# New label orders for a four-chunk software pipeline, with own orders for fill and drain, on one Trainium2 core

## Chip, cores and metric

One core of one Trainium2 chip runs the whole program; one execution of it is what is timed, in device microseconds (us). Lower is better. Engines are named as the profile names them: PE (TensorE matmul), PEld (its weight loads), DVE (VectorE), ACT (ScalarE), POOL (GpSimd), SP (SyncE, which here only issues DMAs).

## What is computed

The input is 4 sequences of 2048 tokens with 256 channels, in float32. Cut to what matters here:

```python
x = x + layernorm(attn(layernorm(x)))
x = x + layernorm(ffn(layernorm(x)))

# attn: time mix, then channel mix, each with a spiking recurrence (lif) over time
k, v = xk @ Wk, xv @ Wv
sr = sigmoid(xr @ Wr)
y = sr * wkv(w_decay, u_first, k, v) @ Wo
k2 = square(relu(xk2 @ fWk))
y2 = sigmoid(xr2 @ fWr) * (k2 @ fWv)

# ffn: 8 heads of 32 channels, 16 small experts each (32 -> 128 -> 32), best 2 mixed
t = (x @ Wm + bm).reshape(-1, 32)
w = softmax(t @ expert_emb)
eo = gelu(t @ W1[e] + b1[e]) @ W2[e] + b2[e]
out = (top2(w) * eo).sum() @ Wo + bo
```

`xk`, `xv`, `xr` are mixes of the normalised input with itself one token earlier. `wkv` and `lif` are recurrences along time. All 16 experts are computed for every head, and the routing weights, zero for all but two, select.

## The kernel before

**Chunks and parts.** Time is cut into 16 chunks of 128 tokens (4 sequences side by side, so 512 columns). Work on a chunk has four parts: `mix(n)`, the time mix; `channel(m)`, the channel mix with projection and routing; `experts(m)`, the 16 experts for 4 pairs of heads; `tail(m)`, the output projection and the last layernorm. Part follows part for a chunk, and one turn of a loop works on four chunks at once: `mix(n)`, `channel(n-1)`, `experts(n-2)`, `tail(n-3)`. Turns n = 3 to 15 are a hardware loop of 13 passes. Around it six steps are written out: the first step with `mix(0)` alone, fill 1 with `mix(1)` and `channel(0)`, fill 2 with `mix(2)`, `channel(1)`, `experts(0)`; then drain 1 with `channel(15)`, `experts(14)`, `tail(13)`, drain 2 with `experts(15)`, `tail(14)`, and `tail(15)` alone.

**The order.** Each part is, for each engine, a Python generator that yields a label ahead of each piece of work. `run(order, *parts)` walks a list of labels and lets the part that stands at this label emit its piece. One list for all five engines, `MERGED`, sets how the parts are laced; a part's own pieces keep their sequence. An engine issues its instructions in that sequence and waits on semaphores, so a piece that waits holds up all that stands behind it on its engine. Before, fill and drain steps walk the same `MERGED` and skip labels of parts that are absent.

**Labels that the text speaks of.** In `experts` there are 64 small turns `i`: `l{i}` (PE, 2 matmuls into one of two PSUM buffers `hp`), `e{i}` (ACT, one Gelu of 128x1024 from `hp` into `g`); after every 4 of them `y{u}` (PE, 8 matmuls from `g` into `rp`) and `c{u}` (DVE, `rp` plus bias times routing weights into `cw`), for which `w{u}` (SP) loads the weights. `y{u}` waits for `c{u-1}`. `q0` and `q1` (PE) sum eight `cw` tiles each into `rp`, and `cb0`, `cb1` (ACT) copy that out; `q0` waits for `c7`, and `y8` for `cb0`. In `mix`: `k`, `v`, `r` and their second halves `k_`, `v_`, `r_` (PE projections into the shared PSUM tile `mp`), `ke`, `ve`, `re` (ACT reads them out; `re` is the tanh for the sigmoid of r), `o` and `dl` (DVE, running maximum and its difference), `ex` (ACT, four exponentials), `pq`, `nm`, `y` (DVE; `pq` two scans, `y` begins with a reciprocal of 128x1024), `u`, `u_` (PE), `li`, `ft`, `fl` (spikes). In `channel`: `d2`, `mx2` (DVE), `r2`, `f0` to `f3`, `kv` to `kv3` (PE), `g0` to `g3` (ACT), `gt`, `li2`, `ap3`, `ap4`, `fl2` (DVE), `t4`, `pj`, `lg`, `wT` (PE), `yt`, `th`, `ra`, `wc` (ACT), `rb`, `rc`, `rd` (DVE routing), `sp0`, `ws`, `sp1` (SP: the projected heads are spread over partitions, the routing weights written out).

**Shared PSUM.** `mp` has two banks; `take_mp` makes the PE wait until the last user's result in a bank has been read.

**Weights.** `prepare_b` on the DVE scales and splits weights between the first step and fill 1: one block of 15 instructions.

Line numbers below are those of the kernel before. The functions in question follow.

Of the kernel before, what the change touches and what calls it, by code (L numbers as in the profile page):

```python
# [37 lines left out]
MERGED = """l0 l1 d2 e0 q1 l2 e1 l3 w0 xl cb1 e2 e3 out mx2 l4 l5 r2 z r2_ e4 y0 e5 l6 rr e6 c0 l7 f0 f0_ e7 l8 l9 y1 g0 w1
c1 f1 e8 l10 e9 e10 l11 f1_ st0 e11 sm0 l12 g1 e12 l13 y2 l14 f2 e13 l15 w2 e14 f2_ e15 l16 c2 ap0 g2 e16 s0 s1
l17 n5 w3 t1 y3 at l18 xb d1 ct e17 f3 e18 w4 c3 l19 f3_ e19 l20 l21 e20 y4 g3 mxk e21 l22 k e22 l23 e23 k_ w5  # L40
l24 ke mxv e24 c4 mxr l25 y5 o e25 s2 w6 l26 fz st kv s3 c5 l27 e26 l28 kv1 e27 e28 l29 kv2 kv3 y6 l30 gt dl c6
e29 li2 xf l31 e30 w7 v l32 e31 e32 v_ l33 y7 e33 c7 ap3 ve l34 l35 e34 ap4 r e35 r_ l36 re q0 ex l37 cb0 e36 y8
pq e37 l38 w8 l39 c8 e38 ft2 l40 e39 e40 w9 l41 e41 nm y9 l42 c9 e42 l43 e43 l44 l45 y10 w10 w11 e44 l46 fl2 e45
l47 e46 t4 e47 l48 c10 e48 y xs l49 yt e49 y11 pj pj_ th c11 tl0 tl1 l50 sm1 l51 w12 e50 l52 e51 e52 l53 y12 e53
l54 c12 lg l55 sp0 e54 w13 e55 l56 ra u l57 e56 rb e57 y13 l58 rc c13 e58 w14 l59 rd l60 e59 e60 l61 y14 wT e61
l62 w15 wc ws c14 l63 u_ e62 e63 li y15 ft c15 fl sp1""".split()
# [1134 lines left out]
```

## Time and profile before

| | |
|---|---|
| three runs | 2452.49 to 2453.7 us, median 2453.38 |
| profiled execution, own time | 2450.57 us |
| span in its profile | 2448.8 us |
| PE busy | 2152.3 us (88%) |
| ACT busy | 1471.7 us (60%) |
| DVE busy | 1398.3 us (57%) |
| POOL busy | 237.9 us (10%) |
| DMA queue q1, share of 16 engines | 31.3% |
| granted PE clock, mean | 0.961 |

The span runs from the first to the last instruction. A busy share is an average over six steps and a loop of different make-up, so it is read by step: the windows view gives busy time of each engine in a stretch and the granted clock there (1.00 is 2.4 GHz, 0.50 is 1.2 GHz). In the timeline view a row's last bracket is how long the engine had sat idle ahead of it and what ended that. A matmul in float32 shows as two records, so four of them stand as x8.

### The profile page before, as it was taken

Reading aid. Unit: us, or ns where it says so; the run is one execution under the profiler, and the core shown is the slowest. Engines: PE = TensorE matmul, PEld = TensorE weight load, DVE = VectorE, ACT = ScalarE, POOL = GpSimd, SP = SyncE. Lnnn points to the kernel's source line nnn. Section 1 sums busy time; section 2 is a strip of 40 time slices with the busy share of each in tenths; the row PEclk is TensorE's granted clock in tenths of the full one; section 3 lists DMA queues with packets and bytes.
Section 4 is the critical chain, followed back from the end, with each engine's and each line's share of the span. In section 5 each row is a group of like instructions: output and inputs, shape, how many; then the busy total and the mean of one; then the engine's idle time right before and its main releaser. Section 6 shows DMA issues by size and latency. Waiting matters only on the chain. (4 is left out here: it accounts for less than half of the span.)

```text
span 2448.8 us, 32156 instructions
## 1 busy us (share of the span) xinstructions
PE 2152.3 (88%) x9824; PEld 951.2 (39%) x9824; DVE 1398.3 (57%) x1892; ACT 1471.7 (60%) x1518; POOL 237.9 (10%) x397
## 2 busy tenths in 40 slices
PE   2567999898999989899998989999898999989886
PEld 1223344343434434343443434344343444434332
DVE  4554565747556474756657475664747556472422
ACT  1114665766666676766666566656766665675664
POOL 2101001010100101010010101001010100101000
PEclk8687999999999999999999999999999999999999
DMA  4002242333324232332423233232323323232442
GB/s 97 9 28 82 69 115 86 96 90 93 110 79 112 80 98 87 103 101 84 110 74 99 86 103 99 86 102 83 96 89 97 105 80 105 86 94 83 112 125 69
DMA packets 119720, 220.44 MB, mean 90 GB/s; under 512 B 34496, under 2 KB 64064, under 8 KB 119616
## 3 DMA queue, kind: packets, MB, share of 16 engines
q1 hardware_dynamic: 119616, 219.42, 31.3%
q14 instruction: 84, 0.69, 0.1%
q8 instruction: 20, 0.33, 0.1%
HBM read 164.79 MB, written 20.97 MB: 76 GB/s over the span
## 5 line engine op out<-in xcount | busy, mean ns | idle before, releaser
L547 ACT ACTIVATE g<-hp,b1t 128x1024 f32<-128x1024 f32 x1024 | 1083.4, 1114 | 568.7 <-PE hp L1095 566.2
L1095 PE MATMUL hp<-ts,w1s 128*128 128x512 f32 x2048 | 745.6, 468 | 97.6 <-ACT g L547 97.5
L942 DVE SCALAR_TENSOR_TENSOR cw<-rp,b2t,wbs 128x1024 f32<-128x1024 f32 x256 | 328.2, 1282 | 430.0 <-PE rp L1109 404.2
L1109 PE MATMUL rp<-g,w 128*32 128x512 f32 x4096 | 516.1, 623 | 56.5 <-DVE cw L942 25.5
L1095 PEld LDWEIGHTS hp<-ts,w1s 128*128 128x128 f32 x2048 | 350.4, 191 | 531.3 <-ACT g L547 296.2
L1009 PE MATMUL mp<-c,fwk 128*128 128x512 f32 x512 | 243.8, 605 | 8.0 <-ACT AT L473 4.5
L1109 PEld LDWEIGHTS rp<-g,w 128*32 128x32 f32 x4096 | 110.1, 111 | 331.2 <-issue 258.9
L1049 PE MATMUL mp<-c,fwv 128*128 128x512 f32 x512 | 227.2, 592 | 1.2 <-ACT s L489 1.2
L438 POOL TENSOR_TENSOR c<-c 128x1024 f32<-128x1024 f32 x64 | 120.7, 1895 | 240.1 <-ACT c L520 237.7
L1049 PEld LDWEIGHTS mp<-c,fwv 128*128 128x128 f32 x512 | 97.0, 190 | 106.4 <-issue 102.5
L1009 PEld LDWEIGHTS mp<-c,fwk 128*128 128x128 f32 x512 | 95.2, 191 | 108.0 <-issue 86.8
L1085 PE MATMUL rp<-cw,stack 128*32 128x512 f32 x1024 | 116.5, 595 | 5.0 <-DVE cw L942 5.0
L849 DVE COPY c<-last_v 128x8 f32<-128x8 f32 x16 | 2.8, 176 | 192.1 <-PE mp L1049 192.1
L801 DVE RECIPROCAL s<-s 128x1024 f32<-128x1024 f32 x16 | 104.7, 6544 | 0.1
L520 ACT ACTIVATE c<-mp 128x1024 f32<-128x1024 f32 x64 | 65.5, 1023 | 57.0 <-PE mp L1009 55.1
L1009 PE MATMUL mp<-s,wo 128*128 128x512 f32 x128 | 68.3, 661 | 34.3 <-DVE last_y L810 24.6
L393 POOL TENSOR_TENSOR tiny_a<-mv_a,eps 128x4 f32<-128x4 f32 x16 | 3.2, 201 | 954.8 <-DVE mv_a L622 954.8
L418 POOL TENSOR_TENSOR tiny_c<-rs,one 128x4 f32<-128x4 f32 x16 | 3.2, 201 | 800.4 <-DVE last_v L871 800.3
L1009 PE MATMUL mp<-c,fwr 128*128 128x512 f32 x128 | 62.0, 629 | 17.9 <-DVE c L842 17.7
L765 DVE SCALAR_TENSOR_TENSOR s<-s,vecs,AT 128x512 f32<-128x512 f32 x96 | 69.1, 776 | 0.1
L509 ACT ACTIVATE c<-mp 128x1024 f32<-128x1024 f32 x16 | 16.4, 1024 | 86.2 <-PE mp L1009 86.2
L1009 PE MATMUL mp<-s,wk 128*128 128x512 f32 x128 | 62.6, 616 | 4.9 <-DVE s L765 3.6
(158 smaller groups left out, 2010.4 us busy)
## 6 DMA issues: line engine op xcount, KB each, us to landing
wbs<-wd SPq DMA_DIRECT2D x1024, 128.0 KB, 2.6
ts<-c SPq DMA_DIRECT2D x512, 64.0 KB, 2.0
xt<-in_L_attn_x SPq DMA_DIRECT2D x16, 512.0 KB, 4.8
c<-in_L_attn_x SPq DMA_DIRECT2D x16, 512.0 KB, 4.4
xps<-c SPq DMA_DIRECT2D x16, 512.0 KB, 3.7
...
```

Of the source, the lines that this page charges most:

```text
L438: pl.tensor_tensor(kk[r], kk[r], kk[r], ALU.mult).then_inc(s["sq"], 1)
L509: sc.activation(TH2, mseg, ACT.Tanh, scale=0.5).then_inc(s["er2"], 1)
L520: sc.activation(kk[r], mp[:, :, :], ACT.Relu).then_inc(s["relu"], 1)
L547: sc.activation(g[:, i % GS], hp[i % 2][:, :, :], ACT.Gelu, bias=b1t[:, e:e + 1]).then_inc(s["g_ok"], 1)
L765: q.did(ve.scalar_tensor_tensor(blk(dst, k), blk(D, k), vec(m, k), before(blk(AT, k)), ALU.mult, ALU.add))
L801: q.did(ve.reciprocal(DEN, DEN))
L942: ve.scalar_tensor_tensor(cw[:, u % CW], rp[:, :, :], b2t[:, gg:gg + 1], wbs[:, i], ALU.add, ALU.mult).then_inc(s["c_ok"], 1)
L1009: t = te.matmul(mp[:, m, :], w[:, k, c:c + P], rhs[:, k, :], start=k == 0, stop=k == nk - 1)
L1049: t = te.matmul(mp[:, h, :], fwv[:, k, h * P:(h + 1) * P], kk[r][:, k % 2, :], start=k == 0, stop=k == FB - 1)
L1085: t = te.matmul(rp[HD * r:HD * r + HD, c, :], stack[:, :], cw[:, (r // 2) * NG + gg, r % 2, :], start=gg == 0, stop=gg == NG - 1)
L1095: t = te.matmul(hp[i % 2][:, h, :], w1s[:, e, :], ts[:, 2 * q + h, :], start=True, stop=True)
L1109: t = te.matmul(rp[HD * j:HD * j + HD, i, :], w2[:, EG * gg + j, :], g[:, (EG * u + j) % GS, i, :], start=True, stop=True)
```

## The change

- `MERGED` is a new list of the same pieces. `re` moves between two halves of the exponentials: `ex` now emits the first two (which give `A2` and `F`), then comes `re`, then `ex2` with the other two.
- Fill and drain steps get lists of their own: `FIRST`, `FILL1`, `FILL2`, `DRAIN1`, `DRAIN2`, and the last tail uses `TAIL`.
- `prepare_b` becomes a part with three pieces, `pb0`, `pb1`, `pb2`, laced into `FIRST`.
- Ahead of the loop the PE waits once until both `mp` banks have been read.

```diff
+FIRST = """xl st0 sm0 ap0 t1 at ct d1 mxk mxv mxr pb0 k k_ ke v v_ ve o dl pb1 ex r r_ re ex2 pq nm y pb2 u u_ li ft sm1 fl""".split()
...
-            run(MERGED, mix(0, first=True))
-            prepare_b()
-            run(MERGED, mix(1), channel(0, first=True))
-            run(MERGED, mix(2), channel(1), experts(0))
+            run(FIRST, mix(0, first=True), prepare_b())
+            run(FILL1, mix(1), channel(0, first=True))
+            run(FILL2, mix(2), channel(1), experts(0))
             with dve.Fori(3, NCH) as n:
                 run(MERGED, mix(n), channel(n - 1), experts(n - 2), tail(n - 3))
-            run(MERGED, channel(NCH - 1), experts(NCH - 2), tail(NCH - 3))
-            run(MERGED, experts(NCH - 1), tail(NCH - 2))
-            run(MERGED, tail(NCH - 1))
+            run(DRAIN1, channel(NCH - 1), experts(NCH - 2), tail(NCH - 3))
+            run(DRAIN2, experts(NCH - 1), tail(NCH - 2))
+            run(TAIL, tail(NCH - 1))
...
+                yield "ex"
+                x = Steps(act, s["act_wkv"], n, 4)
+                act.wait_ge(s["wkv"], n * WKV + 6)
+                x.did(sc.activation(cols(A2), DL, ACT.Exp))
+                x.did(sc.activation(F, DL, ACT.Exp, scale=-1.0))
                 yield "re"
                 act.wait_ge(s["k_ps"], n * 3 + 3)
                 q.did(sc.activation(TH, mseg, ACT.Tanh, scale=0.5))
                 q.end()
-                yield "ex"
-                q = Steps(act, s["act_wkv"], n, 4)
-                act.wait_ge(s["wkv"], n * WKV + 6)
-                q.did(sc.activation(cols(A2), DL, ACT.Exp))
-                q.did(sc.activation(F, DL, ACT.Exp, scale=-1.0))
+                yield "ex2"
                 for k in range(KB):
-                    q.did(sc.activation(blk(E_, k), blk(DL, k), ACT.Exp, bias=uw[:, k:k + 1], scale=-1.0))
+                    x.did(sc.activation(blk(E_, k), blk(DL, k), ACT.Exp, bias=uw[:, k:k + 1], scale=-1.0))
...
             def prepare_b():
                 p = Steps(dve, s["wpre"], 0, WPRE_B, WPRE_A)
+                yield "pb0"
                 dve.wait_ge(s["w_b"], B_LOADS * 16)
...
+                yield "pb1"
+                p.settle()
+                for r in (1, 3):
+                    q = slice(HD * r, HD * r + HD)
+                    p.did(ve.tensor_tensor(w1s[q, :, :], w1raw[q, :, :], w1s[q, :, :].bitcast(F32), ALU.subtract))
+                yield "pb2"
                 p.did(ve.memset(embs[:, :, :], 0.0))
...
+            for bank in range(2):
+                take_mp(None, 0, bank)
             with pe.Fori(3, NCH) as n:
```

**Place 1: the DVE in `mix(0)`.** The rows run from the time-mix products (before L765) to the difference `dl` and the step `pq`. Before:

```order
L765 SCALAR_TENSOR_TENSOR s<-s,vecs,AT 128x512 x6
L772 COPY s<-s 128x8
L774 SCALAR_TENSOR_TENSOR O<-decay,s 128x1032
L778 SCALAR_TENSOR_TENSOR s<-O,wneg,s 128x512 x2
L780 COPY PS<-PS 128x8
L781 COPY QS<-QS 128x8
L785 TENSOR_SCALAR A<-A 128x8x128
```

Now:

```order
L800 SCALAR_TENSOR_TENSOR s<-s,vecs,AT 128x512 x6
L623 TENSOR_SCALAR fwv<-fwv 128x2048
L626 CAST w1s<-g 128x2048
L627 TENSOR_REDUCE mean_w<-fo 128x2
L628 TENSOR_REDUCE mean_w<-bo_b 128x1
L807 COPY s<-s 128x8
L809 SCALAR_TENSOR_TENSOR O<-decay,s 128x1032
L813 SCALAR_TENSOR_TENSOR s<-O,wneg,s 128x512 x2
L815 COPY PS<-PS 128x8
L816 COPY QS<-QS 128x8
L633 TENSOR_TENSOR w1s<-g,w1s 32x2048 x2
L820 TENSOR_SCALAR A<-A 128x8x128
```

The four instructions of `pb0` stand ahead of `o`, the two subtractions of `pb1` ahead of `pq`; the rest (`pb2`) stands between the end of `y` and `li`.

**Place 2: the PE in fill 1.** The rows run from the first `f` projections to the projection `wm`. Before:

```order
L1009 MATMUL mp<-c,fwk 128x512 x12
L996 MATMUL mp<-ident,s 128x128 x8
L1009 MATMUL mp<-c,fwk 128x512 x4
L1009 MATMUL mp<-s,wk 128x512 x4
L1049 MATMUL mp<-c,fwv 128x512 x16
L1009 MATMUL mp<-s,wv 128x512 x4
L1009 MATMUL mp<-s,wr 128x512 x4
L1055 MATMUL mp<-ident,mx 1x128
```

Now:

```order
L1043 MATMUL mp<-c,fwk 128x512 x12
L1030 MATMUL mp<-ident,s 128x128 x8
L1043 MATMUL mp<-c,fwk 128x512 x4
L1083 MATMUL mp<-c,fwv 128x512 x16
L1043 MATMUL mp<-s,wk 128x512 x4
L1043 MATMUL mp<-s,wv 128x512 x4
L1089 MATMUL mp<-ident,mx 1x128
L1043 MATMUL mp<-s,wr 128x512 x4
```

`kv` (weights `fwv`) now stands ahead of `k` (weights `wk`), and `ft2` ahead of `r`.

**Place 3: the loop's turn, ACT around `cb0` and DVE around `y`.** On ACT, L547 is a Gelu, L495 the tanh `re`, L500 to L503 the exponentials, L553 the copy `cb0`. Before:

```order
L547 ACTIVATE g<-hp,b1t 128x1024
L495 ACTIVATE s<-mp 128x1024
L499 ISA
L500 ACT_TABLE_LOAD
L500 ACTIVATE A<-s 128x8x128
L501 ACTIVATE s<-s 128x1024
L503 ACTIVATE s<-s,uw 128x512 x2
```

Now:

```order
L578 ACTIVATE g<-hp,b1t 128x1024
L524 ISA
L525 ACT_TABLE_LOAD
L525 ACTIVATE A<-s 128x8x128
L526 ACTIVATE s<-s 128x1024
L529 ACTIVATE s<-mp 128x1024
L533 ACTIVATE s<-s,uw 128x512 x2
```

The table load and two exponentials stand ahead of the tanh, two behind it; `cb0` still follows all of them. On DVE, L942 is a `c` piece, L801 the reciprocal of `y`, L880 `tl0` and `tl1`. Before:

```order
L942 SCALAR_TENSOR_TENSOR cw<-rp,b2t,wbs 128x1024
L801 RECIPROCAL s<-s 128x1024
L803 SCALAR_TENSOR_TENSOR s<-s 128x1024
L81 REGISTER_ALU
L805 TENSOR_TENSOR s<-s 128x8x128
L806 COPY s<-last_y 128x8
L81 REGISTER_ALU
L808 SCALAR_TENSOR_TENSOR s<-half,s 128x1032
L81 REGISTER_ALU
L810 COPY last_y<-s 128x8
```

Now:

```order
L833 TENSOR_TENSOR s<-s,PS 128x1024
L110 REGISTER_ALU
L970 REGISTER_ALU
L977 SCALAR_TENSOR_TENSOR cw<-rp,b2t,wbs 128x1024
L836 RECIPROCAL s<-s 128x1024
L838 SCALAR_TENSOR_TENSOR s<-s 128x1024
L110 REGISTER_ALU
L840 TENSOR_TENSOR s<-s 128x8x128
L841 COPY s<-last_y 128x8
L110 REGISTER_ALU
L843 SCALAR_TENSOR_TENSOR s<-half,s 128x1032
```

Before, the `c` ahead of the reciprocal is `c10` and the one behind `y` is `c11`; now they are `c9` and `c10`, and `fl2` has moved from between `c9` and `c10` to ahead of `c7`.

## Rows read from the trace of the kernel before

**Rows 1.** Windows: fill 1, fill 2, loop, drain 1; PE, PEld, DVE, ACT, POOL busy, PEclk, DMA.

```profile
88.88:204.24 115.36, 71.56 (x155) 31.72 (x155) 60.68 (x87) 21.96 (x28) 13.07 (x20) 0.77 0.10 26
204.24:346.72 142.48, 130.70 (x586) 56.41 (x590) 82.14 (x104) 92.50 (x95) 13.03 (x20) 0.95 0.31 87
346.72:2202.68 1855.96, 1721.43 (x7990) 766.48 (x7986) 1128.85 (x1522) 1199.64 (x1235) 185.74 (x286) 0.98 0.33 94
2202.68:2332.00 129.32, 117.79 (x557) 51.00 (x549) 48.06 (x70) 78.18 (x78) 8.74 (x6) 0.96 0.34 97
```

**Rows 2.** Timeline, DVE, first step and weights: start, duration, instruction, idle before.

```profile
35.53 0.18 DVE L772 COPY s<-s 128x8 f32<-128x8 f32 x1 [4.94 <-ACT s L489]
...
46.36 0.69 DVE L785 TENSOR_SCALAR A<-A 128x1024 f32<-128x1024 f32 x1 [6.70 <-ACT A L500]
...
75.31 1.23 DVE L816 TENSOR_SCALAR_CACHE_REDUCE s<-mp 128x1024 f32<-128x1024 f32 x1 [6.62 <-PE mp L1009]
...
79.32 1.23 DVE L591 TENSOR_SCALAR fwv<-fwv 128x2048 f32<-128x2048 f32 x1
...
85.65 2.28 DVE L604 TENSOR_TENSOR w1s<-g,w1s 32x2048 fp32r<-32x2048 f32 x1
...
88.88 1.23 DVE L833 TENSOR_TENSOR c<-AT 128x1024 f32<-128x1024 f32 x1
```

**Rows 3.** Timeline, PE (two rows), then DVE (four), fill 1.

```profile
123.91 3.67 PE L1009 MATMUL mp<-s,wk 128*128 128x512 f32 x8 [1.26 <-ACT c L520]
128.78 13.97 PE L1049 MATMUL mp<-c,fwv 128*128 128x512 f32 x32 [1.19 <-ACT s L489]
...
142.88 0.17 DVE L849 COPY c<-last_v 128x8 f32<-128x8 f32 x1 [11.63 <-PE mp L1049]
...
155.04 0.69 DVE L785 TENSOR_SCALAR A<-A 128x1024 f32<-128x1024 f32 x1 [3.07 <-ACT A L500]
...
183.97 0.69 DVE L893 TENSOR_REDUCE rsm<-mp 128x32 f32<-128x512 f32 x1 [3.11 <-PE mp L1068]
...
200.65 1.23 DVE L816 TENSOR_SCALAR_CACHE_REDUCE s<-mp 128x1024 f32<-128x1024 f32 x1 [5.83 <-PE mp L1009]
```

**Rows 4.** Windows: one turn of the loop, up to the end of `kv3` and from there.

```profile
1769.90:1840.00 70.10, 69.37 (x296) 32.78 (x298) 30.75 (x53) 41.40 (x43) 11.82 (x13) 1.00 0.28 86
1840.00:1912.70 72.70, 63.06 (x322) 26.14 (x322) 55.85 (x64) 50.86 (x52) 2.47 (x9) 0.95 0.37 101
```

**Rows 5.** Timeline, the same turn: PE `q0` and `y8`, ACT `re` to Gelu 36.

```profile
1854.14 3.64 PE L1085 MATMUL rp<-cw,stack 128*32 128x512 f32 x32
...
1860.24 1.92 PE L1109 MATMUL rp<-g,w 128*32 128x512 f32 x16 [1.81 <-ACT comb L553]
...
1853.77 1.02 ACT L495 ACTIVATE s<-mp 128x1024 f32<-128x1024 f32 x1 [1.77 <-PE mp L1009]
...
1858.10 1.32 ACT L503 ACTIVATE s<-s,uw 128x512 f32<-128x512 f32 x2
1859.60 0.59 ACT L553 COPY comb<-rp 128x512 f32<-128x512 f32 x1 [0.18 <-ACT s L503]
1860.20 1.28 ACT L547 ACT_TABLE_LOAD   x1
1861.50 6.16 ACT L547 ACTIVATE g<-hp,b1t 128x1024 f32<-128x1024 f32 x6
```

**Rows 6.** Timeline, the same turn: DVE reciprocal and `c11`, PE `l52` and `y12`.

```profile
1875.12 6.54 DVE L801 RECIPROCAL s<-s 128x1024 f32<-128x1024 f32 x1
...
1886.84 1.28 DVE L942 SCALAR_TENSOR_TENSOR cw<-rp,b2t,wbs 128x1024 f32<-128x1024 f32 x1 [0.20 <-DVE last_y L810]
...
1885.17 0.74 PE L1095 MATMUL hp<-ts,w1s 128*128 128x512 f32 x2 [1.43 <-ACT g L547]
...
1888.18 3.64 PE L1109 MATMUL rp<-g,w 128*32 128x512 f32 x16 [1.28 <-DVE cw L942]
```

**Rows 7.** Timeline, SP's queue: the second half of the spread, `sp1`.

```profile
1909.41 10.06 SPq L291 DMA_DIRECT2D ts<-c  x16
```

More of the change, by code:

```diff
@@ L42 @@
[L42 to L46, printed above, removed]
+TAIL = "xb q1 cb1 out z n5 fz st".split()
@@ new lines @@
+MERGED = """w0 xl l0 e0 l1 q1 e1 l2 cb1 l3 e2 d2 out l4 e3 mx2 xb r2 w1 l5 e4 z r2_ y0 n5 c0 e5 l6 l7 rr e6 f0 e7 f0_ l8 l9
+y1 w2 g0 f1 e8 e9 st0 l10 c1 l11 sm0 e10 e11 f1_ g1 l12 w3 l13 e12 e13 y2 l14 c2 f2 l15 ap0 e14 f2_ e15 g2 l16
+e16 l17 t1 y3 at ct s0 e17 d1 c3 l18 w4 e18 f3 fz l19 f3_ mxk e19 st g3 l20 l21 w5 e20 y4 l22 c4 e21 k e22 l23
+l24 e23 k_ w6 l25 y5 s1 e24 mxv e25 mxr s2 ke l26 o c5 l27 w7 kv e26 s3 kv1 l28 e27 kv2 l29 kv3 e28 e29 y6 gt
+l30 v l31 li2 e30 xf c6 dl v_ ap3 e31 ap4 ve l32 l33 e32 e33 y7 l34 ft2 e34 fl2 c7 l35 e35 r l36 r_ ex q0 re l37
@@ new lines @@
+ex2 cb0 w8 y8 xs e36 l38 pq e37 l39 e38 e39 l40 e40 l41 c8 y9 l42 nm w9 e41 l43 w10 c9 e42 e43 l44 l45 y e44 y10
+e45 l46 e46 t4 yt w11 l47 e47 l48 c10 e48 l49 pj pj_ th y11 tl0 e49 tl1 l50 l51 c11 e50 lg e51 l52 w12 l53 y12 u
+e52 l54 ra sm1 e53 e54 rb c12 w13 l55 e55 l56 sp0 rc e56 rd l57 y13 c13 e57 l58 e58 w14 l59 e59 l60 wT l61 w15
+wc e60 y14 c14 e61 l62 e62 ws l63 sp1 u_ e63 y15 li c15 ft fl""".split()
+FIRST = """xl st0 sm0 ap0 t1 at ct d1 mxk mxv mxr pb0 k k_ ke v v_ ve o dl pb1 ex r r_ re ex2 pq nm y pb2 u u_ li ft sm1 fl""".split()
@@ new lines @@
+FILL1 = """d2 xl mx2 st0 r2 sm0 r2_ rr f0 f0_ g0 f1 f1_ s0 g1 f2 s1 f2_ g2 ap0 s2 t1 at ct d1 f3 f3_ mxk mxv g3 mxr kv s3
+kv1 kv2 kv3 xf gt li2 ap3 k k_ ap4 ke v v_ ve ft2 r o dl ex fl2 r_ re xs t4 yt ex2 pj pj_ th pq nm tl0 y tl1 lg
+u ra sm1 u_ rb rc li sp0 rd wT wc ws sp1 ft fl""".split()
+FILL2 = """d2 w0 l0 e0 l1 l2 e1 mx2 e2 l3 l4 e3 e4 l5 e5 y0 l6 e6 l7 l8 e7 e8 l9 e9 c0 r2 r2_ w1 rr y1 l10 e10 l11 e11 c1
+f0 f0_ l12 l13 y2 e12 e13 g0 l14 w2 l15 e14 f1 c2 l16 e15 f1_ l17 y3 xl e16 l18 g1 e17 e18 l19 f2 e19 w3 f2_ g2
@@ new lines @@
+l20 l21 st0 s0 c3 e20 sm0 ap0 t1 at ct e21 d1 w4 y4 c4 s1 s2 l22 f3 mxk l23 e22 e23 f3_ g3 mxv l24 w5 l25 e24 y5
+e25 l26 l27 e26 s3 e27 k k_ l28 ke e28 mxr l29 c5 y6 e29 w6 kv l30 kv1 kv2 l31 o kv3 e30 l32 c6 dl w7 e31 gt l33
+y7 e32 w8 v e33 l34 li2 e34 xf v_ ve l35 ap3 ap4 l36 ft2 e35 r ex fl2 c7 r_ pq re q0 ex2 l37 cb0 e36 w9 e37 y8
+l38 e38 l39 t4 c8 nm l40 e39 w10 e40 l41 yt y9 l42 e41 c9 e42 l43 e43 l44 sm1 l45 e44 y pj y10 w11 pj_ c10 l46
+e45 th l47 e46 xs l48 tl0 e47 tl1 l49 y11 e48 e49 c11 w12 l50 lg l51 e50 w13 l52 e51 ra rb sp0 l53 e52 y12 e53 u
@@ new lines @@
+l54 l55 e54 c12 l56 e55 w14 l57 rc y13 e56 l58 e57 e58 l59 rd e59 l60 wT l61 wc c13 e60 y14 e61 c14 l62 l63 e62
+e63 w15 u_ li y15 ws c15 ft fl sp1""".split()
+DRAIN1 = """xb l0 d2 l1 e0 e1 w0 q1 l2 cb1 mx2 e2 w1 l3 out r2 e3 z l4 n5 fz st l5 r2_ e4 e5 rr y0 l6 c0 l7 f0 f0_ e6 e7 l8
+e8 l9 y1 l10 e9 c1 l11 g0 e10 w2 e11 f1 s0 l12 l13 e12 y2 e13 w3 l14 l15 c2 e14 f1_ e15 l16 w4 g1 l17 e16 y3 l18
+e17 s1 e18 l19 e19 f2 l20 l21 c3 y4 e20 e21 l22 l23 e22 f2_ e23 g2 l24 c4 l25 e24 e25 y5 w5 c5 l26 e26 l27 e27
@@ new lines @@
+f3 l28 l29 w6 e28 e29 y6 l30 l31 w7 e30 f3_ s2 l32 e31 l33 c6 e32 y7 g3 l34 e33 kv e34 l35 c7 l36 q0 kv1 w8 e35
+l37 cb0 e36 y8 l38 e37 l39 kv2 e38 e39 l40 c8 e40 l41 w9 y9 e41 c9 l42 w10 e42 l43 s3 kv3 l44 e43 e44 gt l45 y10
+xf li2 c10 l46 e45 ap3 l47 ap4 ft2 e46 e47 l48 e48 l49 y11 l50 e49 l51 w11 w12 e50 l52 fl2 t4 e51 xs l53 c11 y12
+yt e52 e53 w13 pj pj_ th l54 tl0 c12 tl1 l55 e54 lg l56 e55 e56 ra l57 y13 e57 l58 l59 e58 l60 rb e59 sp0 c13
+e60 l61 w14 y14 e61 l62 l63 w15 e62 rc e63 c14 y15 rd wT wc ws sp1 c15""".split()
@@ new lines @@
+DRAIN2 = """l0 w0 e0 l1 q1 l2 e1 cb1 l3 e2 out z l4 e3 l5 e4 e5 y0 w1 l6 c0 e6 l7 l8 e7 l9 e8 y1 l10 e9 l11 c1 e10 e11 l12
+l13 y2 e12 w2 l14 e13 e14 c2 l15 e15 w3 l16 l17 e16 y3 e17 l18 l19 n5 c3 e18 l20 e19 e20 l21 w4 y4 l22 e21 w5 c4
+l23 e22 e23 l24 e24 l25 xb e25 y5 l26 c5 e26 fz l27 e27 w6 l28 w7 e28 l29 y6 l30 e29 e30 l31 l32 e31 e32 c6 w8
+l33 y7 l34 st e33 l35 e34 l36 c7 q0 e35 cb0 l37 e36 y8 e37 c8 l38 e38 l39 l40 e39 l41 e40 w9 y9 e41 l42 e42 c9
+l43 e43 l44 l45 e44 y10 l46 e45 w10 c10 w11 w12 e46 l47 e47 l48 l49 e48 e49 y11 l50 e50 l51 e51 c11 l52 l53 e52
@@ L1146, in mp_last @@
                     mp_user[bank] = (label, n - 1 if label in MIX else n - 2)
-            run(MERGED, mix(0, first=True))
-            run(MERGED, mix(1), channel(0, first=True))
-            run(MERGED, mix(2), channel(1), experts(0))
+            run(FIRST, mix(0, first=True))
+            run(FILL1, mix(1), channel(0, first=True))
+            run(FILL2, mix(2), channel(1), experts(0))
+            for bank in range(2):
+                take_mp(None, 0, bank)
             with pe.Fori(3, NCH) as n:
@@ L1154, in _ @@
             mp_last(NCH)
-            run(MERGED, channel(NCH - 1), experts(NCH - 2), tail(NCH - 3))
-            run(MERGED, experts(NCH - 1), tail(NCH - 2))
-            run(MERGED, tail(NCH - 1))
+            run(DRAIN1, channel(NCH - 1), experts(NCH - 2), tail(NCH - 3))
+            run(DRAIN2, experts(NCH - 1), tail(NCH - 2))
+            run(TAIL, tail(NCH - 1))
 _INS = ["L0_attn_" + n for n in ("x ln1_s ln1_b ln2_s ln2_b tmk tmv tmr w_decay u_first Wk Wv Wr Wo f_tmk f_tmr "
```

50 lines of the change are left out of this document (22 added, 28 removed).

## The prediction

> **What bounds the kernel now.** I read the windows view first, cut at the steps, because the mean share hides that they differ. The reader is to see that the loop takes 1855.96 us for 13 turns, 142.8 each, and that the PE is busy in 93% of it, while DVE has 61% and ACT 65% [rows 1]. So a turn is worth 13 times whatever PE time it loses, and fill 1, with the PE at 62%, is bound by something else.
>
> Next I cut one turn in two, at the end of `kv3` [rows 4]. In the first 70.10 us the PE is busy for 69.37 at full clock: there only fewer matmuls could help, and the change has the same ones. In the second 72.70 us it is busy for 63.06 and the granted clock is 0.95. That is 9.64 us of waits, and about 0.05 x 2 x 72.7 = 7.3 us at the lower level (1.2 GHz), which an estimate prices at up to 3.6 us of lost PE time. Up to 13 us of 142.8 can be won per turn, all in the second half.
>
> The timeline then says which waits these are. At `y8` the PE waits 1.81 for the copy `cb0`, because ACT has had tanh, table load and four exponentials since the last `r` matmul; the Gelus restart only after another table load [rows 5]. At `l52` it waits 1.43 for a Gelu and at `y12` 1.28 for `c11`, which stands on the DVE behind the whole of `y`, 1875.12 to 1886.64 [rows 6]. That `y12` then takes 3.64 where `y8` takes 1.92 [rows 5, 6]: the waits there have cost it the clock as well.
>
> **First step and weights.** The block of `prepare_b` runs from 79.32 to 88.88, 9.56 us in which the DVE does nothing for a chunk [rows 2]. `pb1`, two subtractions of 2.28, goes into the 6.70 that the DVE waits for the exponentials; `pb0` into the 4.94 ahead of `o`, and `pb2` into the 6.62 ahead of `li` [rows 2]. Together these two are 9.56 - 4.56 = 5.0. If the weights' loads land late, `pb0` delays `o`: by nothing at best, by under 5.0 at worst; I take 0.5, since `o` waits 4.94 anyway. The exponentials no longer stand behind r's matmuls: `dl` is through at 46.36 - 6.70 = 39.7, and with 4.6 of `pb1` behind it `pq` starts at 44.3 instead of 46.36. Sum: -9.6 - 2.0 + 1.0 (for `pb0` and the settling between pieces) = **-10.6**; bounds -12 and -6. The cover fails if a piece outgrows its wait; each us of that costs one.
>
> **Fill 1.** Here the two chains of `mix(1)` and `channel(0)` share the DVE. `kv` starts 4.9 us earlier, because `k` (123.91 to 128.78, with its hand-over) no longer stands ahead of it [rows 3], so `gt` moves from 142.88 to 138. Then three waits of the DVE have other work to cover them: 3.07 for exponentials (now ahead of the tanh), 3.11 for `lg` (now run on the PE while the DVE is in `y`), 5.83 for `u_` (now behind `rb` and `rc`) [rows 3]. That is -16.9. Against it, `o`, which used to run during `kv`, now follows `gt`: 2.5 of the 4.1 from 35.53 to 39.7 that `o` and `dl` take in the first step [rows 2]. And `wT`, its copy, `ft` and `fl` now come one behind the other at the end, where part of them stood inside: about 3.6, an estimate. Sum: **-10.8**; bounds -16.9 and -4 (if half of the covers fail).
>
> **The loop, 13 turns.** (a) `cb0`. After the last matmul of `r`, ACT has only the tanh (1.02) and two exponentials (1.32) left: 1853.77 + 2.34 = 1856.1. By then `q0` isn't through, which ends at 1854.14 + 3.64 = 1857.8. So `cb0` follows `q0` instead of ACT: 1857.8 + 0.2 + 0.59 = 1858.6, and `y8` starts 1.6 earlier [rows 5]. This needs the load (1.28) and the first two exponentials to fit in during `r`, `l36` and `r_`, and `dl` to be done; it now stands behind `c6`, three DVE pieces after `gt`.
>
> The trace has a Gelu starting 1.30 after its table load of 1.28 began [rows 5]. The Trainium skill's page "ScalarE: Activation LUTs" (What ACT_TABLE_LOAD costs) adds a drain of about 1380 ns to every switch; the trace doesn't show it here. By that page the exponentials would end 1.4 later, `cb0` would gain some 0.2 instead of 1.6, and the total would be 2372 us, an estimate.
>
> (b) `y`. It now starts after `c9`, not `c10`. It takes 11.5 us from 1875.12 to where `c11` may go (1886.84 less its 0.20 wait), and a `c` takes 1.28 [rows 6]. `y11` waits for `c10`, so it can start 1.3 + 11.5 + 1.3 = 14.1 after `y9` ends. The PE meanwhile has eight small turns at ACT's pace of 1.03 each (6.16 for six [rows 5]), one ACT copy and `pj` (3.67 for eight such records, as `k` [rows 3]): 8.2 + 1.0 + 3.7 = 12.9. So a wait of about 1.3 remains at `y11`, and another of 1.3 at `l49`, behind the copy `yt`. What goes is the 1.43, the 1.28 [rows 6], and about 2.4 for the clock (3.64 - 1.92 = 1.7 at `y12` alone). Net -5.1 + 2.6 = -2.5. Bounds: -5.1 if both new waits vanish, +2.6 if the clock falls as before and the two old waits stay in another place.
>
> (c) The other waits of the second half are 9.64 - 1.81 - 1.43 - 1.28 = 5.1. With `lg` four small turns earlier, `u` finds its bank read out; the exponential `ra` and its two table loads still starve the PE. I take -0.9 of 5.1.
>
> A turn: -1.6 - 2.5 - 0.9 = -5.0, so 137.8; 13 turns: **-65**. Bounds per turn +0.1 and -7.6.
>
> **Fill 2** has the loop's second half too: -5. But `mx2` must wait for `sp1`, whose issue alone takes 10.06 [rows 7] and now begins later against the end of fill 1. Ten small turns stand ahead of `r2` to cover that; I charge 1 (0 to 8). **-4**. **Drain 1** loses 129.32 - 117.79 = 11.5 to waits [rows 1], since `channel(15)` is packed into its first half and the experts then run alone at ACT's pace. `DRAIN1` spreads it over all 64 small turns; I take **-7** (-11.5 to -1). **Drain 2 and the last tail** keep PE and ACT order: 0. The wait for both banks ahead of the loop comes once: +0.7.
>
> **Sum.** -10.6 - 10.8 - 65 - 4 - 7 + 0.7 = -96.7. Against the profiled execution's own 2450.57 that is **2354 us**. The median of the three runs, 2453.38, lies 2.8 above it, within the 0.2% (4.9 us) that about marks what a measurement of this kernel can tell from no change.
>
> **Rivals.**
>
> A. *The clock falls in every turn all the same.* The two waits at `l49` and `y11` lie close together, as those at `l52` and `y12` did. 2.4 back per turn, 13 x 2.4 = 31, **2385**. For it: the clock is 1.00 in the first half, where the PE hardly waits, and 0.95 in the second [rows 4]. Against: there is now full PE work between the two waits. The Trainium skill's page "TensorE: Matmul & The Clock Gate" (HAM oscillation) says that waits which recur with every pass make the clock fall anew in each; this trace agrees, with 0.98 over all 13 turns [rows 1].
>
> B. *ACT's pace takes what (b) and (c) free.* The Gelus of the second half run one behind the other, six in 6.16 [rows 5]; a PE that arrives earlier then only waits for Gelus. The loop keeps (a) alone, 13 x 1.6 = 21, and all gives **2398**. Against: ACT is busy for only 50.86 of that half's 72.70 [rows 4].
>
> C. *The DVE becomes the bound and it gets slower.* From `kv3` on, `gt`, `li2`, `c6`, `dl`, `ap3`, `ap4`, `fl2`, `c7` now stand in one row, and `q0` waits for `c7`, `cb0` for `q0`, `y8` for `cb0`. DVE is busy for 55.85 of the half's 72.70 [rows 4]. Each us that `c7` comes late costs 13. My count has `c7` ready as the PE reaches `q0`; the other steps give 31.7, so it decides from 5.0 + 31.7/13 = 7.4 us late per turn. At 8.5 late: **2468**. Against: `fl2` with its branch would have to grow several times.
>
> D. *Both new waits vanish*, because the PE arrives later than I count: 13 x 2.6 = 34 more, **2320**.
>
> E. *The change doesn't do what it says*: `dl` comes too late for the exponentials to start ahead of the tanh, and ACT stands as before: 21 less, **2375**.
>
> **How the numbers follow.** Forecast 0.50 (2335 to 2370), A 0.16, B 0.14, D 0.10, E 0.04, C 0.04, and 0.02 for a case near C's turning point that ends within 0.2%. Faster 0.94, same 0.02, slower 0.04. The range reaches from below D, with the lower bounds of the fills, to above B: 2312 to 2408.
>
> **What would show it.** Right: 13 turns in about 1791 us; the wait at `y8` for `cb0` under 0.4; the DVE's reciprocal right behind a `c` and no wait at `y12`; no block of weights between `fl` and `d2`, so that fill 1 starts near 78 and fill 2 near 183; drain 1 near 122. Wrong: a wait of the PE before `q0` for `c7` (C), a clock still at 0.98 in the loop (A), Gelus without gaps from 38 on and the turn at 141 (B), table load and tanh back to back with `r_` already done (E).

## The result, and the profile after

The changed kernel takes 2384.85 us (2380.52 to 2391.01) against 2453.54 before: a ratio of 0.9722 with a 95% interval of 0.970 to 0.9745. The gain is 2.8%, where the forecast had 4.0%, 2354 us. The sign and the range were right and the size was not: 31 us are missing, 37 in the profiled execution (59.6 of 96.7). The profiled execution took 2391.01 us, the longest of the four, with a span of 2389.2, which is 59.6 less than before.

Windows of the changed kernel, cut at the same events as [rows 1] to within 0.2 us: first step, fill 1, fill 2, loop, and the two drains with the last tail as two rows. After the window and its length come the busy time of PE, PEld, DVE, ACT and POOL, PEclk, the DMA's share and GB/s.

```profile
0.00:74.97 74.97, 20.46 (x41) 8.71 (x41) 47.41 (x68) 11.39 (x16) 14.87 (x61) 0.86 0.35 79
74.97:176.90 101.93, 65.26 (x154) 28.56 (x154) 60.20 (x87) 21.73 (x28) 20.72 (x20) 0.84 0.10 30
176.90:318.46 141.56, 128.25 (x566) 55.00 (x566) 80.21 (x104) 90.82 (x95) 14.06 (x20) 0.97 0.32 91
318.46:2150.78 1832.32, 1706.29 (x7999) 761.68 (x8002) 1102.73 (x1523) 1207.04 (x1237) 197.72 (x286) 0.99 0.33 95
2150.78:2272.60 121.82, 114.58 (x577) 52.02 (x573) 49.08 (x72) 80.61 (x80) 8.79 (x6) 0.99 0.35 102
2272.60:2389.20 116.60, 87.41 (x496) 35.44 (x488) 29.93 (x44) 66.08 (x66) 2.42 (x4) 0.96 0.33 99
```

| stage | before | after | difference | forecast |
|---|---|---|---|---|
| first step, weights | 88.88 | 74.97 | -13.9 | -10.6 |
| fill 1 | 115.36 | 101.93 | -13.4 | -10.8 |
| fill 2 | 142.48 | 141.56 | -0.9 | -4 |
| loop, 13 turns | 1855.96 | 1832.32 | **-23.6** | **-65** |
| drains, last tail | 246.1 | 238.4 | -7.7 | -7 |

Outside the loop the forecast had 32.4 (31.7 with the wait for both banks, +0.7, which this table has in fill 2), and the trace shows 35.9. Everything that is missing is missing in the loop: 140.95 us a turn, not 137.8. So the next cut is one undisturbed turn, at the end of `kv3` as in [rows 4]:

```profile
1586.40:1657.20 70.80, 69.90 (x300) 32.98 (x301) 29.10 (x53) 41.60 (x43) 11.81 (x13) 1.00 0.32 93
1657.20:1726.03 68.83, 60.02 (x323) 25.34 (x323) 55.69 (x64) 51.08 (x52) 3.40 (x9) 1.00 0.35 99
```

The first half is as full as before; in the second the PE still lacks 8.8 us. The PE's timeline of that half says what it waits for now (start, duration, engine, line, instruction, idle time before it and who ended it): `q0`, `y8`, the wait at `l49`, `y11`, and the wait at `l55`.

```profile
1673.38 3.64 PE L1119 MATMUL rp<-cw,stack 128*32 128x512 f32 x32 [1.86 <-DVE cw L977]
1676.95 0.74 PE L1129 MATMUL hp<-ts,w1s 128*128 128x512 f32 x2
1677.80 1.92 PE L1143 MATMUL rp<-g,w 128*32 128x512 f32 x16
...
1695.08 0.73 PE L1129 MATMUL hp<-ts,w1s 128*128 128x512 f32 x2 [1.19 <-ACT g L578]
...
1700.19 1.92 PE L1143 MATMUL rp<-g,w 128*32 128x512 f32 x16 [0.95 <-DVE cw L977]
...
1711.14 0.74 PE L1129 MATMUL hp<-ts,w1s 128*128 128x512 f32 x2 [0.95 <-ACT g L578]
```

`y8` no longer waits for `cb0` (1.81 before, [rows 5]), and `l52` and `y12` no longer wait [rows 6]. But `q0`, which did not wait before, waits 1.86 for `c7`. The DVE's timeline shows why `c7` is late: the answer of `ft2` (the PE's transpose of the row maxima) is read, `fl2` decides and branches between the two `tick` copies, and only then comes `c7`.

```profile
1667.70 0.27 DVE L767 TENSOR_REDUCE fm<-mp 1x1 f32<-1x128 f32 x1
1668.01 0.20 DVE L769 TENSOR_SCALAR flag<-fm,dirty 1x1 int32<-1x1 f32 x1
1668.24 0.15 DVE L648 COPY tick<-tick 128x1 f32<-128x1 f32 x1
1671.62 0.15 DVE L648 COPY tick<-tick 128x1 f32<-128x1 f32 x1 [3.22 <-issue]
1671.69 0.16 DVE L906 SCALAR_TENSOR_TENSOR last_v<-c 128x8 f32<-128x8 f32 x1
1672.04 1.28 DVE L977 SCALAR_TENSOR_TENSOR cw<-rp,b2t,wbs 128x1024 f32<-128x1024 f32 x1 [0.19 <-DVE last_v L906]
```

By the branch I mean all that lies between the two copies: the load of the flag and its test, and the jump over the code that would redo the recurrence. The branch costs 3.22 us here and 3.22 to 3.50 in all 13 turns. In fill 1, fill 2 and drain 1 the same `fl2` costs 1.02, `fl`'s branch 1.02 to 1.06 in the loop, and before the change both cost 0.97 to 1.04 from fill 1 on. The trace's records of the instructions between the copies say which part grew: load and test take 0.68 us here and in `fl` of the same turn, the jump to the next instruction 2.69 here and 0.49 there. The code of `fl2` is unchanged; its place in the DVE's program is not.

### The profile page after: what moved, and what is told of

Same layout as the page of the kernel before. It is cut to its first block and busy times, and to the rows that moved or that the text cites. A ratio compares the mean times of both kernels' runs of the same rounds, so it can differ in the third digit from the quotient of the medians.

```text
span 2389.2 us, 32154 instructions
## 1 busy us (share of the span) xinstructions
PE 2122.2 (89%) x9824; PEld 941.4 (39%) x9824; DVE 1369.6 (57%) x1892; ACT 1477.7 (62%) x1518; POOL 258.6 (11%) x397
## 5 line engine op out<-in xcount | busy, mean ns | idle before, releaser
L1143 PE MATMUL rp<-g,w 128*32 128x512 f32 x4096 | 503.1, 610 | 22.1 <-DVE cw L977 14.8
L1119 PE MATMUL rp<-cw,stack 128*32 128x512 f32 x1024 | 124.6, 630 | 29.6 <-DVE cw L977 29.6
L551 ACT ACTIVATE c<-mp 128x1024 f32<-128x1024 f32 x64 | 65.7, 1026 | 60.6 <-PE mp L1043 58.6
L1119 PEld LDWEIGHTS rp<-cw,stack 128*32 128x32 f32 x1024 | 31.6, 114 | 113.1 <-issue 65.0
L793 DVE TENSOR_TENSOR s<-AT 128x1024 f32<-128x1024 f32 x16 | 19.6, 1226 | 98.4 <-ACT AT L502 98.4
```

The lines of the kernel that those rows point to most:

```text
L551: sc.activation(kk[r], mp[:, :, :], ACT.Relu).then_inc(s["relu"], 1)
L793: ve.tensor_tensor(D, cols(AT), before(AT), ALU.subtract).then_inc(s["d1"], 1)
L1119: t = te.matmul(rp[HD * r:HD * r + HD, c, :], stack[:, :], cw[:, (r // 2) * NG + gg, r % 2, :], start=gg == 0, stop=gg == NG - 1)
L1143: t = te.matmul(rp[HD * j:HD * j + HD, i, :], w2[:, EG * gg + j, :], g[:, (EG * u + j) % GS, i, :], start=True, stop=True)
```

## The experiments

Theory 1: the loop's missing gain is this long branch, and it is long because of where its instructions lie. Rival 2: it is long for another reason. Rival 3: ACT's pace or the DVE's chain sets the turn, and the wait at `q0` only stands in for it. The kernel before ran beside each group; ratios are against it.

**e1.** Nothing but 64 instructions at the start of the DVE's program, where it idles for the weights:

```diff
             dve.sem_inc(s["ap5"], START["ap5"])
+            for _ in range(128):
+                dve.wait_ge(s["fin"], START["fin"])
```

> The changed kernel with 128 always-satisfied waits (64 instructions) at the very start of the DVE's program, where the DVE idles for the first weights: the same work in the same order, every later DVE instruction 64 places further on. Theory 1, the branch behind fl2 in the loop costs 3.2 us instead of 1.0 because of where its instructions lie, and it holds c7 and so q0 of every turn: the idle time behind the tick of fl2 falls to about 1.0 us in the 13 turns, PE's wait at q0 falls from 1.9 to under 0.3 us, a turn from 141.0 to about 138 to 139 us, and the time from 2384.9 to 2345 to 2362 us. Rival 2, the branch is longer for another reason (what stands ahead of it, the data, the clock): it stays at 3.2 us and the time at 2379 to 2391 us. Rival 3, ACT's or the DVE's pace sets the turn anyway: the branch falls to 1.0 us, but the waits come back at y11 or l49 and the time stays above 2375 us.

Measured: 2358.67 us, ratio 0.9622 [0.9603, 0.9641]. The DVE at `fl2`, then the PE at `q0`, in e1:

```profile
1368.18 0.15 DVE L650 COPY tick<-tick 128x1 f32<-128x1 f32 x1 [1.04 <-issue]
1368.25 0.16 DVE L908 SCALAR_TENSOR_TENSOR last_v<-c 128x8 f32<-128x8 f32 x1
1368.61 1.28 DVE L979 SCALAR_TENSOR_TENSOR cw<-rp,b2t,wbs 128x1024 f32<-128x1024 f32 x1 [0.19 <-DVE last_v L908]
```

```profile
1370.21 3.64 PE L1121 MATMUL rp<-cw,stack 128*32 128x512 f32 x32
...
1397.02 1.92 PE L1145 MATMUL rp<-g,w 128*32 128x512 f32 x16 [0.98 <-DVE cw L979]
```

The branch is 1.02 to 1.04 in every turn, `q0` does not wait, and the loop's window is

```profile
320.45:2115.70 1795.25, 1694.03 (x8000) 759.65 (x8002) 1104.58 (x1522) 1206.96 (x1237) 186.06 (x286) 1.00 0.33 97
```

138.1 a turn against 137.8 forecast. Theory 1 holds, rivals 2 and 3 fall. Of the 37.1 us between the two loops, 13 x 1.9 = 25 is the wait at `q0`: the lines view of the two loops, changed kernel and e1, has 28.2 and 3.0 us of waits (after the second bar) for `q0` and `q1`.

```profile
L1119 PE MATMUL rp<-cw,stack 128*32 128x512 f32 x848 | 104.7, 638 | 28.2 <-DVE cw L977 28.2
L1121 PE MATMUL rp<-cw,stack 128*32 128x512 f32 x848 | 97.6, 601 | 3.0 <-DVE cw L979 3.0
```

The other 12 is clock: for the same matmuls the PE is busy for 1706.29 us in one loop and 1694.03 in the other. By the trace's clock records, counting the stretches that begin inside the loop, it spent 31 us of the changed kernel's loop at 1.2 GHz and 7 us here; if a stretch at half speed costs half of itself, that is the same 12. Before the change it was 68 us.

**e2.** The same with 160 instructions:

```diff
+            for _ in range(320):
+                dve.wait_ge(s["fin"], START["fin"])
```

> The same with 320 waits (160 instructions). Theory 1 in a wider form (any place but the one that the change happens to have): 1.0 us and 2345 to 2362 us. Rival 2: 3.2 us here and at 64. Rival 3: the time does not follow the branch.

Measured: 2383.22 us, 0.9717 [0.9697, 0.9737]. The time was that of the narrower form, but by another branch: `fl2`'s stayed at 1.02 to 1.04, and `fl`'s at the turn's end became long, 2.47 to 2.77. DVE, e2, from `fl` to `mx2`, and the PE at `r2`:

```profile
1304.31 0.15 DVE L650 COPY tick<-tick 128x1 f32<-128x1 f32 x1 [2.54 <-issue]
1304.38 0.16 DVE L860 SCALAR_TENSOR_TENSOR last_v<-s 128x8 f32<-128x8 f32 x1
1308.10 1.22 DVE L870 TENSOR_TENSOR c<-AT 128x1024 f32<-128x1024 f32 x1 [3.56 <-issue]
1309.62 2.74 DVE L879 SCALAR_TENSOR_TENSOR c<-c,vecs,AT 128x512 f32<-128x512 f32 x4 [0.29 <-DVE c L870]
```

```profile
1311.17 1.98 PE L1045 MATMUL mp<-c,fwr 128*128 128x512 f32 x4 [1.50 <-DVE c L879]
```

So 1.5 us more in the branch at the other end of the turn makes `r2` wait 1.50 for `mx2`, where e1 has 0.17; in the loop these waits add up to 19.7 us, in e1 to 1.5. The PE is busy for 7.9 us longer there, with 17 us at 1.2 GHz instead of 7, and the start is 2.9 longer (`d2` at 79.2, not 76.3). Together that is 29.0 of the 30.3 between the two profiled spans; the medians lie 24.6 apart. The 136 of e5 below were chosen from these places.

**e3.** `fl2` one place later in `MERGED`:

```diff
-... l34 ft2 e34 fl2 c7 l35 e35 ...
+... l34 ft2 e34 c7 fl2 l35 e35 ...
```

> The changed kernel with fl2 one place later in the loop's order, directly behind c7. The branch stays near 3.2 us (its place moves by 3 instructions) but c7 comes some 4 us earlier. Theory 1: PE's wait at q0 falls from 1.9 to under 0.3 us; the DVE's work up to c8 and nm is as much as before, so c9 can come only about 1.0 us earlier (the DVE waits 0.98 us for PE there) and the wait at y11 grows from 0.95 to about 1.9 us: a turn is 0.5 to 1.5 us shorter besides fewer clock falls, the time 2350 to 2378 us. Rival 3, q0's wait is hidden by what follows: 2380 to 2391 us.

Measured: 2374.51 us, 0.9686 [0.9666, 0.9707]. The branch is still 3.01 to 3.04, `q0` no longer waits, and the 0.95 at `y11` has become 1.86. PE in e3, at `y11`:

```profile
1409.01 1.92 PE L1143 MATMUL rp<-g,w 128*32 128x512 f32 x16 [1.86 <-DVE cw L977]
```

As expected: from `gt` to `nm` the DVE has no gap over 0.25 us but the branch, so what the branch takes comes out at the next thing that the PE wants of it. A turn is 139.7 here, 140.95 in the changed kernel and 138.1 in e1: the other order hides nearly half of the stall, and only a short branch removes it.

**e4.** The weights' second part behind the first step, in `FIRST`:

```diff
-... mxr pb0 k k_ ke v v_ ve o dl pb1 ex r r_ re ex2 pq nm y pb2 u u_ li ft sm1 fl
+... mxr k k_ ke v v_ ve o dl ex r r_ re ex2 pq nm y u u_ li ft sm1 fl pb0 pb1 pb2
```

> The changed kernel with the second part of the weight preparation again in one piece behind the first step (pb0, pb1, pb2 behind fl), in the changed order of instructions within it. The forecast's term for this part was -10.6 us and the trace shows the first fill starting 13.9 us earlier. If that gain is the split: the first fill starts about 10 to 14 us later, near 85 to 89 us, and the time is 2393 to 2400 us. If the fill's first work was not gated by the DVE's preparation: 2383 to 2388 us. The place of the loop moves by one instruction, so the branch of fl2 should stay near 3.2 us.

Measured: 2398.53 us, 0.979 [0.9763, 0.9817]. DVE in e4, first and last of the block, then `d2`:

```profile
73.63 1.23 DVE L623 TENSOR_SCALAR fwv<-fwv 128x2048 f32<-128x2048 f32 x1
...
83.67 1.23 DVE L868 TENSOR_TENSOR c<-AT 128x1024 f32<-128x1024 f32 x1
```

Fill 1 starts 8.7 later. So of the 13.9 won there, 8.7 come from the split and the other 5.2 (88.88 - 83.67) from the rest of the first step, where the exponentials in front had been given 2.0. The medians differ by 13.7, the profiled spans by 6.1; the rest of the difference was not located, beyond that the changed kernel's profile is of its longest run.

**e5.** 136 instructions:

```diff
+            for _ in range(272):
+                dve.wait_ge(s["fin"], START["fin"])
```

> The changed kernel with 272 always-satisfied waits (136 instructions) at the start of the DVE's program. By the counts of the runs so far, a branch of the loop was long where the stretch from it to its target held the place 1096 to 1100 (the changed kernel, fl2 behind c7) or 1608 to 1612 (160 instructions: fl's branch 2.5 us instead of fl2's), counted in instructions of the DVE's program. With 136 the loop's 481 instructions lie at 1111 to 1591, between these two places. Expected by that reading: both branches 1.0 us in all turns, and, if the step back to the loop's start is long for the same reason, the idle time before d2 falls from 3.5 us to near 1 us; if the step back is long for being a step back, it stays at 3.4 to 3.9. PE's wait at q0 stays under 0.3 us. The time is that of 64 instructions, 2350 to 2363 us, since PE does not wait for d2. Rival: a branch is long again, 2375 to 2391 us.

Measured: 2358.98 us, 0.9626 [0.9606, 0.9647], both branches 0.99 to 1.04 in all turns, the idle time before `d2` 3.44 to 3.74. As good as e1. The step back to the loop's start keeps its length at this place too.

**e6.** e1, with the tanh of `r` ahead of the exponentials in the generator (`re` is yielded first) and in the four lists that have them; in `MERGED`:

```diff
-... r l36 r_ ex q0 re l37 ex2 cb0 w8 y8 ...
+... r l36 r_ q0 re ex l37 ex2 cb0 w8 y8 ...
```

> The kernel with 64 instructions more on the DVE (2358.7 us), with tanh of r again in front of the first two exponentials on ACT, all six exponentials together behind it, in every stage. The forecast gave the exponentials in front 1.6 us a turn at cb0 and y8 (term (a)): 13 x 1.6 = 21 us, a wait of y8 for cb0 of some 1.8 us back in the trace, and 2373 to 2388 us. Rival: the gain came with the new order of the other parts and the exponentials in front do nothing by themselves: 2353 to 2364 us. A middle result, 2364 to 2373, would mean that y8's wait is partly covered.

Measured: 2409.3 us, 0.983 [0.9809, 0.9851]; 50.6 us more than e1, more than either theory gave. PE at `y8`, then ACT up to `cb0`, in e6:

```profile
1410.29 3.49 PE L1145 MATMUL rp<-g,w 128*32 128x512 f32 x16 [2.27 <-ACT comb L584]
```

```profile
1403.83 1.02 ACT L524 ACTIVATE s<-mp 128x1024 f32<-128x1024 f32 x1 [2.35 <-PE mp L1045]
1404.95 1.28 ACT L529 ACT_TABLE_LOAD   x1
...
1409.65 0.58 ACT L584 COPY comb<-rp 128x512 f32<-128x512 f32 x1 [0.18 <-ACT s L533]
```

The wait is 2.27, and `y8` takes 3.49 instead of 1.92: the clock falls there (a record of 1.2 GHz begins at 1410.5). 141.6 a turn against 138.1 is 3.5, where (a) had 1.6. Of the 53.3 us between the profiled spans, the loop takes 45.2 and the first step and the fills 8.1.

**e7.** e1, with `y` directly behind `c10` in `MERGED`:

```diff
-... l45 y e44 y10 e45 l46 e46 t4 yt w11 l47 e47 l48 c10 e48 ...
+... l45 e44 y10 e45 l46 e46 t4 yt w11 l47 e47 l48 c10 y e48 ...
```

> The kernel with 64 instructions more on the DVE (2358.7 us), with the step y (the reciprocal and what follows it, 11.5 us of the DVE) again directly behind c10 instead of ahead of it. The forecast gave this order 2.5 us a turn (term (b)): c11 and y12 late again, with the clock falling there: 13 x 2.5 = 32 us and 2380 to 2398 us; y11's wait for c10 of 0.95 us goes away, which may leave 1.5 us a turn and 2374 to 2384 us. Rival, the DVE's order does not matter while ACT paces the l's: 2353 to 2366 us.

Measured: 2397.81 us, 0.9781 [0.9761, 0.9801]; 39.1 more than e1, 3.0 a turn where (b) had 2.5. The wait is neither at `y12` nor at `y11` but at `lg`. PE at `lg`, and the DVE's end of `y` and `tl0`, `tl1`, in e7:

```profile
1423.07 2.00 PE L1104 MATMUL mp<-embs,c 128*128 128x64 f32 x16 [2.71 <-DVE c L917]
```

```profile
1422.06 0.17 DVE L847 COPY last_y<-s 128x8 f32<-128x8 f32 x1
1422.27 1.41 DVE L917 SCALAR_TENSOR_TENSOR c<-mp,bmt,c 128x512 fp32r<-128x512 f32 x2
```

The late `y` delays the projection's low half, which `lg` reads and which in the changed order comes early; the clock records show 55 us at 1.2 GHz instead of 7.

**e8.** The edits of e1 and e3 together.

> The kernel with 64 instructions more on the DVE and fl2 behind c7 as well. With the branch at 1.0 us PE does not wait at q0, so c7 earlier has nothing to give: 2353 to 2363 us, the same as 2358.7 us within 0.2%. Rival: the DVE's chain from gt over c7 to y still sets y11, and its order pays: under 2352 us.

Measured: 2360.43 us, 0.9624 [0.9602, 0.9647]: no different from e1. With a short branch `c7` is in time, and earlier buys nothing.

**e9.** The edits of e1, e6 and e7 together.

> The kernel with 64 instructions more on the DVE (2358.7 us) with both single steps taken back: tanh of r ahead of the exponentials (50.6 us by itself) and y behind c10 (39.1 us by itself). If the two are independent: 2358.7 + 50.6 + 39.1 = 2448 us, and all that the new order of the other parts gives is what the fills and drains won. If they share a cost (the PE comes late to both places, and one wait covers the other; one fall of the clock instead of two): 2415 to 2440 us. The forecast's terms (a) and (b) together were 13 x 4.1 = 53 us, which would give 2412 us.

Measured: 2439.6 us, 0.9953 [0.9937, 0.9968], 80.9 more than e1, nearly the sum of the two. Its loop:

```profile
328.40:2197.10 1868.70, 1725.81 (x7999) 775.94 (x8002) 1104.31 (x1522) 1207.83 (x1237) 185.60 (x286) 0.98 0.32 93
```

That is 1.0 us a turn longer than before the change. The other moves in the loop, taken without these two, win nothing there.

**e10.** The kernel before, with 180 instructions:

```diff
+            for _ in range(360):
+                dve.wait_ge(s["fin"], START["fin"])
```

> The kernel before with 360 always-satisfied waits (180 instructions) at the start of the DVE's program, nothing else. fl's branch in the loop then goes from place 1502 to 1632 and holds 1608 to 1612; fl2's goes from 1296 to 1428 and holds neither place. If the place alone makes a branch long, in any kernel: fl's branch about 2.5 us instead of 1.0 in the loop's turns, fl2's 1.0; the time 5 us more for the longer start and up to 1.5 us a turn, 2453 to 2477 us. If the long branch belongs to the changed kernel's order: 1.0 us at both, 2449 to 2457 us.

Measured: 2458.71 us, 1.004 [1.0027, 1.0054]. From fill 1 on both branches stay at 0.98 to 1.04, so the places read out of e1 to e3 are no rule, though e5 agreed with it. The time lies in the range that went with a long branch, though neither is long: `d2` comes 3.6 later (92.52), from the waits at the start, and the rest of the difference was not located.

**e11.** e1, with `y` cut ahead of its scan; the new label `yb` follows `c10` in `MERGED` and `y` elsewhere:

```diff
                 q.did(ve.tensor_tensor(cols(s2), NUM, DEN, ALU.mult))
+                yield "yb"
                 q.did(ve.tensor_copy(s2[:, :, 0:1], last_y[:, :, :]))
```

> The kernel with 64 instructions more on the DVE (2358.7 us), and y cut in two in the loop: the reciprocal and the products ahead of c10, the scan with its copies (2.9 us) behind it. PE's wait of 0.95 us at y11 for c10 is the last wait for the DVE in a turn; c10 comes up to 2.6 us earlier and u, which waits for the scan, is not due before y12. Theory: the wait goes, 0.95 us a turn, 13 x 0.95 = 12 us: 2342 to 2352 us. Rival, ACT paces the l's behind y11, so they wait 0.95 us longer for a Gelu: 2354 to 2363 us.

Measured: 2338.89 us, 0.9541 [0.9528, 0.9554], the best of all and 3 us below the range expected. DVE in e11 (the last product of `y`, `c10`, the scan), the PE at `y11`, and the loop:

```profile
1383.58 1.23 DVE L842 TENSOR_TENSOR s<-s 128x1024 f32<-128x1024 f32 x1
1384.72 1.28 DVE L980 SCALAR_TENSOR_TENSOR cw<-rp,b2t,wbs 128x1024 f32<-128x1024 f32 x1
...
1386.12 2.31 DVE L846 TENSOR_TENSOR_SCAN s<-half,s 128x1032 f32<-128x1032 bf16 x1
```

```profile
1387.99 1.92 PE L1146 MATMUL rp<-g,w 128*32 128x512 f32 x16
```

```profile
321.00:2099.90 1778.90, 1691.60 (x8003) 758.43 (x8006) 1104.07 (x1521) 1205.75 (x1237) 185.75 (x286) 1.00 0.34 98
```

136.8 a turn. The wait for `c10` is gone, and with it the last fall of the clock: the records show none that begins in the loop. 13 x 0.98 = 12.7 and 7 / 2 = 3.4 are 16.1; the loop lost 16.4.

## Why the prediction was right and wrong

**The loop, -65: the term that failed.** What the forecast put in (a) and (b) happened: `y8` does not wait, `l52` and `y12` do not wait, two waits near 1.3 remain at `l49` and `y11` (1.19 and 0.95). The step that was wrong stands in rival C: "My count has `c7` ready as the PE reaches `q0`". That count carried `fl2`'s branch over from the trace of before, at 1.0. It costs 3.2 in the new place, `c7` is 1.9 late, and 13 turns pay 25 us for it and about 12 for the clock. e1 gives the branch its old cost and the loop comes out at 138.1 a turn, 0.3 from the forecast.

**(a), (b), (c), the parts.** Taken back one at a time, (a) is worth 3.5 a turn (forecast 1.6) and (b) 3.0 (2.5); taken back together 5.7. (c), the rest, costs 1.0 where 0.9 was to be won. The sum, -4.7 (142.8 to 138.1), is near the forecast's -5.0, but from other sizes, and that is luck. (a) was undersized for two reasons: in the new order the tanh first would cost 2.27 at `y8`, not 1.81, and the fall of the clock that such a wait brings with it was charged to (b) alone.

**Rivals.** C named the place, the mechanism and the chain, and was dismissed by "would have to grow several times"; it grew about three times, which is worth 37 us and does not turn the sign. (Its price of 2468 at 8.5 late comes to 2354 + 13 x 8.5 = 2464 by the prediction's own numbers.) A was half right: the clock falls in 7 of 13 turns of the changed kernel, before in 10, which the mean of 0.98 could not tell; four of the nine falls are at `q0`, five some 40 us later behind `l55`. The records show 31 us at the lower level instead of 68. That A's price of 2385 is the time measured is luck: A put all of the loss to a clock that falls at `l49` and `y11`, and it was a third of it, at other places. The Trainium skill's page "TensorE: Matmul & The Clock Gate" (HAM oscillation) says that recurring waits make the clock fall anew. The runs agree that it returns with the waits, though not in every turn: 55 us in e7 (longest wait 2.71 a turn), 31 in the changed kernel (1.86), 7 in e1 (1.19 and 0.98), none in e11, where the 0.98 is gone and two of 1.18 and 0.95 for Gelus remain. How often a wait near 1 us brings a fall is not settled: e5 and e8, with the branches as short as in e1, show 14 and 20 us. B falls with e1 and e11, where ACT does the same work in 138.1 and 136.8 a turn. D is what e11 does on purpose for one of the two waits. E falls with ACT's timeline of the changed kernel, the same turn: table load, two exponentials, tanh.

```profile
1669.23 1.28 ACT L525 ACT_TABLE_LOAD   x1
1670.53 1.06 ACT L525 ACTIVATE A<-s 128x1024 f32<-128x1024 f32 x1
1671.49 1.04 ACT L526 ACTIVATE s<-s 128x1024 f32<-128x1024 f32 x1
1672.44 1.00 ACT L529 ACTIVATE s<-mp 128x1024 f32<-128x1024 f32 x1
```

**Table loads.** The forecast took no drain behind one. In these rows the load begins at 1669.23 and the exponential 1.30 later; no drain shows, nor on either side of the load in [rows 5].

**First step and fill 1** were under-forecast by 3.3 and 2.6, inside the bounds for fill 1 and 1.9 beyond the bound of -12 for the first step. e4 puts the split at 8.7 and the rest of the step at 5.2.

**Fill 2, -4: missed by 3.** The charge for `sp1` was 1. DVE and PE of the changed kernel, at `mx2` and `r2` of fill 2, and the PE at `r2` before:

```profile
187.40 2.74 DVE L877 SCALAR_TENSOR_TENSOR c<-c,vecs,AT 128x512 f32<-128x512 f32 x4 [6.44 <-DMA ts<-c]
```

```profile
188.87 5.16 PE L1043 MATMUL mp<-c,fwr 128*128 128x512 f32 x8 [2.28 <-DVE c L877]
```

```profile
210.66 5.46 PE L1009 MATMUL mp<-c,fwr 128*128 128x512 f32 x8 [1.92 <-DVE c L842]
```

So `sp1`'s transfers still reach `r2`, and the waits at `l48` and `y11` are 1.43 and 1.12. The wait for both banks, forecast beside this stage at 0.7, falls into it and takes 1.79 (PE at 317.40). This is read from the traces alone; no run took `sp1` apart. **Drains, -7:** -7.7.
